# Graph convolutions as (adj h) W instead of adj (h W), with hidden layers kept node by node

### What is the reference?

```python
# x (16, 512, 256), adj (16, 512, 512), W (256, 256), b (256)
def gcn(h, W, b):
    support = jnp.einsum('bnf,fh->bnh', h, W)
    return jnp.einsum('bnm,bmh->bnh', adj, support) + b
h = relu(gcn(x, W1, b1))
h = relu(gcn(h, W2, b2))
h = gcn(h, W3, b3)
return layernorm(x + h, axis=-1)      # eps 1e-5
```

### What does the change do?

All three layers multiply by adj first. The aggregates take h with nodes on partitions as the stationary operand and give (adj h) with features on partitions; the dense products take that as the stationary operand and give nodes on partitions again. The biases b1 and b2 are then rows, equal on all partitions, and VectorE adds them in PSUM; ScalarE's single pass is ReLU into hi, and VectorE's lo pass takes max(z, 0) - hi. The TensorE step now reaches over three graphs, b, b+1 and b+2, and all aggregates share the two banks acc_a. The engines' orders are new. GpSimd adds b3 to x two graphs ahead. The last graph keeps its old order in layers 2 and 3 (h W first).

```diff
-        b1_col = sb("b1_col", [P, FT])
+        b_rows = sb("b_rows", [P, 2, F])
...
+        acc_d = [[bank(f"acc_d{p}{k}") for k in range(2)] for p in range(2)]
...
@@ sync
+            for layer, bias in enumerate((b1, b2)):
+                sp.dma_start(b_rows[:, layer], bias.partition_broadcast(P)).then_inc(bias_loaded, DMA)
...
@@ gpsimd
             def step(r, u, split):
-                bias_x(r, u)
                 if split:
                     lo_of_x(r, u + 2)
+                    bias_x(r, u + 2)
                 root(r, u, HALF_PARTS)
...
@@ tensor
+            def aggregate(hi, lo, s, free, count, done):
+                for f in range(FT):
+                    cols = slice(f * P, (f + 1) * P)
+                    pe.wait_ge(free, count + f + 1)
+                    for k in range(MT):
+                        mm = three_passes(acc_a[f][:], hi[:, k, cols], lo[:, k, cols],
+                                          adjT_hi[s][:, k], adjT_lo[s][:, k], k == 0, k == MT - 1)
+                    mm.then_inc(done, 1)
+            def aggregate1(r, u):
+                c = graph(r, u)
+                pe.wait_ge(x_lo_ready, c + 1)
+                pe.wait_ge(adjT_lo_ready, MT * (c + 1))
+                aggregate(x_hi, x_lo, u % SLOTS, ax2_lo_ready, 2 * (c - 1), ax1_done)
+            def aggregate2(r, u):
+                c = graph(r, u)
+                pe.wait_ge(h1_lo_ready, 2 * c + 2)
+                aggregate(h1_hi, h1_lo, u % SLOTS, ax3_lo_ready, 2 * (c - 1), ax2_done)
+            def aggregate3(r, u):
+                s, b = u % SLOTS, graph(r, u)
+                for f in range(FT):
+                    cols = slice(f * P, (f + 1) * P)
+                    for k in range(MT):
+                        if f == 0 and k % PER_BANK == 0:
+                            pe.wait_ge(h2_lo_ready, 2 * b + k // PER_BANK + 1)
+                        mm = three_passes(acc_a[f][:], h2_hi[:, k, cols], h2_lo[:, k, cols],
+                                          adjT_hi[s][:, k], adjT_lo[s][:, k], k == 0, k == MT - 1)
+                    mm.then_inc(ax3_done, 1)
+            def dense(accs, layer, axT_hi, axT_lo, ax_lo_ready, done, c):
+                for h, acc in enumerate(accs):
+                    for n in range(h * PER_BANK, (h + 1) * PER_BANK):
+                        cols = slice(n * P, (n + 1) * P)
+                        at = n % PER_BANK * F
+                        for k in range(FT):
+                            if n == 0:
+                                pe.wait_ge(ax_lo_ready, 2 * c + k + 1)
+                            mm = three_passes(acc[:, at:at + F], axT_hi[:, k, cols], axT_lo[:, k, cols],
+                                              w_hi[:, layer, k], w_lo[:, layer, k], k == 0, k == FT - 1)
+                    mm.then_inc(done, 1)
...
             def step(r, u):
-                aggregate(r, u + 1)
-                hidden2(r, u)
+                dense2(r, u)
                 dense1(r, u + 1)
-                support3(r, u, SPREAD)
-                support2(r, u + 1)
-                output(r, u, HALF_PARTS)
+                aggregate3(r, u)
+                aggregate2(r, u + 1)
+                dense3(r, u)
+                aggregate1(r, u + 2)
...
@@ scalar
-            def step(r, u, ahead, turning):
+            def step(r, u, turning):
                 b = graph(r, u)
-                if ahead:
-                    ax(b + 1)
+                h2(b)
+                h1(b + 1)
                 if turning:
                     hi_of_turn(r, u + 2, 0)
                     hi_of_turn(r, u + 2, 1)
-                h2(b)
-                if ahead:
-                    h1(b + 1)
-                s3(b)
-                if ahead:
-                    s2(b + 1)
+                ax3(b, 0)
                 if turning:
                     hi_of_turn(r, u + 2, 2)
                     hi_of_turn(r, u + 2, 3)
+                ax3(b, 1)
+                ax2(b + 1, 0)
+                ax2(b + 1, 1)
+                if turning:
+                    ax1(b + 2, 0)
+                    ax1(b + 2, 1)
...
@@ vector
+            def relu_lo_of(lo, acc, hi, hi_ready, lo_ready, c, half):
+                dve.wait_ge(hi_ready, 2 * c + half + 1)
+                nc.vector.scalar_tensor_tensor(lo[half], acc[half][:], 0.0, hi[half].bitcast(F32), ALU.max,
+                                               ALU.subtract).then_inc(lo_ready, 1)
+            def bias_of(acc, layer, done, biased, c, half):
+                z = acc[half][:].rearrange("p (t f) -> p t f", f=F)
+                dve.wait_ge(done, 2 * c + half + 1)
+                nc.vector.tensor_tensor(z, z, b_rows[:, layer].unsqueeze(1).broadcast_to([P, PER_BANK, F]), ALU.add
+                                        ).then_inc(biased, 1)
...
-            def step(r, u, turning):
+            def step(r, u):
                 b = graph(r, u)
-                ax(b + 1)
-                if turning:
-                    turn_pair(r, u + 2, 0)
-                h2(b)
-                h1(b + 1)
-                if turning:
-                    hi_of_x(r, u + 2)
-                s3(b)
-                s2(b + 1)
-                if turning:
-                    turn_pair(r, u + 2, 2)
+                z2(b, 0)
+                hi_of_x(r, u + 2)
+                h2(b, 0)
+                z2(b, 1)
+                turn(r, u + 2, 0)
+                h2(b, 1)
+                z1(b + 1, 0)
+                turn(r, u + 2, 1)
+                h1(b + 1, 0)
+                z1(b + 1, 1)
+                lo_of_turn(r, u + 2, 0)
+                h1(b + 1, 1)
+                lo_of_turn(r, u + 2, 1)
+                ax3(b, 0)
+                turn_pair(r, u + 2, 2)
+                ax3(b, 1)
+                ax2(b + 1, 0)
+                ax2(b + 1, 1)
                 dve.wait_ge(x_biased, b + 1)
                 add(r, u, HALF_PARTS)
+                ax1(b + 2, 0)
                 scale(r, u, HALF_PARTS, mean)
+                ax1(b + 2, 1)
```

More of the change, by code:

```diff
@@ L93, in gcn_resnorm @@
         x_lo = sb("x_lo", [P, MT, F], F32R)
[L94 to L97, removed]
+        ax1T_hi = sb("ax1T_hi", [P, FT, N], F32R)
+        ax1T_lo = sb("ax1T_lo", [P, FT, N], F32R)
+        ax2T_hi = sb("ax2T_hi", [P, FT, N], F32R)
+        ax2T_lo = sb("ax2T_lo", [P, FT, N], F32R)
+        ax3T_hi = sb("ax3T_hi", [P, FT, N], F32R)
+        ax3T_lo = sb("ax3T_lo", [P, FT, N], F32R)
+        h1_hi = sb("h1_hi", [P, MT, F], F32R)
+        h1_lo = sb("h1_lo", [P, MT, F], F32R)
+        h2_hi = sb("h2_hi", [P, MT, F], F32R)
+        h2_lo = sb("h2_lo", [P, MT, F], F32R)
         h2T_hi = sb("h2T_hi", [P, FT, N], F32R)
         h2T_lo = sb("h2T_lo", [P, FT, N], F32R)
-        s2_hi = sb("s2_hi", [P, MT, F], F32R)
-        s2_lo = sb("s2_lo", [P, MT, F], F32R)
         s3_hi = sb("s3_hi", [P, MT, F], F32R)
@@ L117, in gcn_resnorm @@
         acc_a = [bank(f"acc_a{k}") for k in range(2)]
[L118 to L124, removed]
+        acc_d = [[bank(f"acc_d{p}{k}") for k in range(2)] for p in range(2)]
+        first_turned = turned + acc_d[0]
+        HALF_PARTS = [(i, range(i * PER_BANK, (i + 1) * PER_BANK), acc_d[0][i]) for i in range(HALVES)]
+        LAST_PARTS = [(i, range(i, i + 1), acc)
+                      for i, acc in enumerate([acc_d[1][0], turned[0], turned[1], acc_d[1][1]])]
         tile_loaded = [sem(f"tile_loaded{t}") for t in range(MT)]
@@ L223, in _ @@
             load_x(0, 2)
+            sp.dma_start(b2_col[:], b2.rearrange("(t p) -> p t", p=P), allow_slow_non_contiguous=True
+                         ).then_inc(bias_loaded, DMA)
             with rounds(ENGINE.SP) as r:
@@ L275, in _ @@
                                         ).then_inc(x_tile_lo_ready if t < MT - 1 else x_lo_ready, 1)
+            lo_of_x(0, 1)
             pool.wait_ge(b3_loaded, DMA)
-            lo_of_x(0, 1)
+            bias_x(0, 0)
+            bias_x(0, 1)
             with rounds(ENGINE.Pool) as r:
@@ L311, in turn_second, with aggregate_first @@
                 mm.then_inc(turn_done, 1)
[L313 to L318, removed]
+            def aggregate_first():
                 for k in range(MT):
-                    if first_graph and k < MT - 1:
+                    if k < MT - 1:
                         pe.wait_ge(x_tile_lo_ready, k + 1)
-                    elif first_graph:
+                    else:
@@ L323, in aggregate @@
                         pe.wait_ge(x_lo_ready, 1)
                     x_k = [(x_hi[:, k, f * P:(f + 1) * P], x_lo[:, k, f * P:(f + 1) * P]) for f in range(FT)]
-                    pe.wait_ge(adjT_hi_ready, MT * c + k + 1)
+                    pe.wait_ge(adjT_hi_ready, k + 1)
                     if k < MT - 1:
                         for acc, (hi, lo) in zip(acc_a, x_k):
-                            nc.tensor.matmul(acc[:], hi, adjT_hi[s][:, k], start=k == 0, stop=False)
-                            nc.tensor.matmul(acc[:], lo, adjT_hi[s][:, k], start=False, stop=False)
```

(230 more changed lines are left out.)

30 lines of the change are left out of this document (15 added, 15 removed).

### Where does the old version spend its time?

The page is one execution under the profiler, slowest core; times in us unless marked ns, Lnnn a source line. Parts: engine busy times, 40 slices in busy tenths (PEclk is TensorE's granted clock), DMA queues, the critical chain, the costliest instruction groups (busy, mean ns, idle before and its releaser), DMA issues.

```text
span 422.3 us, 6953 instructions
## 1 busy us (share of the span) xinstructions
PE 412.9 (98%) x2533; PEld 369.8 (88%) x2533; DVE 308.7 (73%) x653; ACT 173.8 (41%) x292; POOL 102.6 (24%) x76
## 2 busy tenths in 40 slices
PE   7999999999999999999999999999999999999993
PEld 4888989898898989989898898989989898898993
DVE  3645877959688695877959687795977869685557
ACT  3536263262624516263352625426163451625230
POOL 3131222323023232212323122232302223122022
PEclk9999999999999999999999999999999999999999
DMA  7895055190824919055290924819073391101002
GB/s 232 225 156 60 2 140 60 53 146 25 148 26 116 82 50 148 6 142 52 78 121 25 156 18 124 74 50 149 25 137 38 102 100 41 59 2 50 2 2 100
DMA packets 135805, 35.06 MB, mean 83 GB/s; under 512 B 117104, under 2 KB 134768, under 8 KB 135792
## 3 DMA queue, kind: packets, MB, share of 16 engines
q1 hardware_dynamic: 135648, 34.74, 46.6%
q10 hardware_dynamic: 144, 0.13, 0.1%
HBM read 26.48 MB, written 8.39 MB: 83 GB/s over the span
## 4 chain that ended last, share of the span: by engine, by line
PE 94%; DVE 2%; DMA 1%; ACT 0%; issue 0%; SPq 0%; POOL 0%; DVEq 0%
PE acc_b L290 10%; PE acc_b L292 10%; PE acc_c L290 10%; PE acc_b L291 10%; PE acc_c L291 10%; PE acc_c L292 10%; PE acc_a L328 5%; PE acc_a L292 5%; PE acc_a L291 5%; PE acc_a L290 5%; PE acc_a L329 5%; PE acc_a L332 5%; DMA x_rows<-in_x 1%; DVE y L652 1%; DVE stats L638 0%
## 5 line engine op out<-in xcount | busy, mean ns | idle before, releaser
L240 POOL TENSOR_TENSOR x_lo<-x_rows,x_hi 128x1024 fp32r<-128x1024 f32 x15 | 36.1, 2406 | 161.6 <-DVE x_hi L598 152.5
L290 PE MATMUL acc_c<-s_hi,adjT_hi 128*128 128x256 f32 x248 | 70.3, 283 | 0.2 <-DVE s_lo L571 0.2
L292 PE MATMUL acc_c<-s_hi,adjT_lo 128*128 128x256 f32 x248 | 70.2, 283 | 0.0
L291 PE MATMUL acc_c<-s_lo,adjT_hi 128*128 128x256 f32 x248 | 70.2, 283 | 0.0
L476 ACT ACTIVATE axT_hi<-acc_a 128x512 fp32r<-128x512 f32 x32 | 19.2, 599 | 108.1 <-PE acc_a L292 106.8
L255 POOL TENSOR_TENSOR rstd<-var_eps,minus_half 128x2 f32<-128x2 f32 (+1 forms) x34 | 24.9, 732 | 147.8 <-DVE var_eps L626 143.5
L469 ACT ACTIVATE adjT_hi<-turned 128x512 fp32r<-128x512 f32 x62 | 36.7, 600 | 56.0 <-DVE turned L554 50.4
L652 DVE TENSOR_SCALAR y<-y,mean,rstd 128x256 f32<-128x256 f32 x60 | 50.9, 891 | 4.7 <-POOL rstd L255 4.7
L292 PE MATMUL acc_b<-adjT_hi,s_lo 128*128 128x512 f32 x128 | 49.9, 390 | 0.0
L290 PE MATMUL acc_b<-adjT_hi,s_hi 128*128 128x512 f32 x128 | 49.8, 389 | 0.0
L291 PE MATMUL acc_b<-adjT_lo,s_hi 128*128 128x512 f32 x128 | 49.8, 389 | 0.0
(11 more groups left out here) (83 smaller groups left out, 970.3 us busy)
## 6 DMA issues: line engine op xcount, KB each, us to landing
adj_raw<-in_adj SPq DMA_DIRECT2D x60, 256.0 KB, 6.0
out_y<-y SPq DMA_DIRECT2D x31, 256.0 KB, 2.2
x_rows<-in_x SPq DMA_DIRECT2D x15, 512.0 KB, 3.5
adj_raw<-in_adj SPq DMA_DIRECT2D x1, 1024.0 KB, 8.0
w_raw<-in_W SPq DMA_DIRECT2D x3, 256.0 KB, 4.6
x_rows<-in_x SPq DMA_DIRECT2D x4, 128.0 KB, 4.6
b_rows<-in_b SPq DMA_DIRECT2D x1, 512.0 KB, 11.8
out_y<-y SPq DMA_DIRECT2D x1, 128.0 KB, 2.3
```

Of the source, the lines that this page charges most:

```text
L240: nc.gpsimd.tensor_tensor(x_lo[:], x_rows[s][:], x_hi[:].bitcast(F32), ALU.subtract).then_inc(x_lo_ready, 1)
L290: nc.tensor.matmul(acc, st_hi, mv_hi, start=start, stop=False)
L291: nc.tensor.matmul(acc, st_hi, mv_lo, start=False, stop=False)
L292: return nc.tensor.matmul(acc, st_lo, mv_hi, start=False, stop=stop)
```

### What were the times without the change?

| what | value |
|---|---|
| time, median of 3 | 424.42 us (424.29 to 424.79) |
| time of the profiled execution's span | 422.3 us |
| TensorE matmuls busy | 412.9 us (98%), 2533 of them |
| VectorE busy | 308.7 us (73%), 653 instructions |
| ScalarE busy | 173.8 us (41%) |
| GpSimd busy | 102.6 us (24%) |
| chain that ended last | PE 94%, DVE 2%, DMA 1% |

### What did the forecast say?

TensorE was taken to bound the kernel: 424.4 us plus 14 x 1.35 = 19 us of waits, less 2 us of narrower work, perhaps nothing net at the ends, gave 441 us, stated as 440 us; range 429 to 446 us.

### What happened to the run time?

Slower: a run takes 18.0% more time than it did.

The changed kernel takes 500.87 us (median of 4 runs, 499.03 to 503.97) against 424.61 us of the kernel before (4 runs): a ratio of 1.1804, 95% interval 1.178 to 1.1829. That is 76.3 us slower; the forecast was 440 us.

The account below looks back on a forecast made before the run.

Parts of the forecast that it names:

- the waits of aggregate2: In each step TensorE waits for VectorE's low halves of ax3: about 1.35 us per step, 19 us over 14 steps.
- the other hand-overs: Hand-overs between engines in a step, other than ax3's low halves to aggregate2: claimed to have slack, so no wait.
- the rival case: VectorE's chains run 1.4 us shorter per step, TensorE never waits, kernel about 422.5 us; chance of faster 0.13.
- each further pass in line: On VectorE, one subtraction alone takes 0.69 us; the next in line was claimed to add about 0.62 us.
- The narrower work: TensorE's matmuls per graph go from 60 wide, 96 narrow to 72 and 72: about 2 us back over 14 steps.
- the ends: Work ahead of and behind the 14 full steps: claimed to make perhaps nothing net.

### Why was the prediction wrong?

**The main cause is one that it left out: the load of x comes late, and VectorE's queue stops for it.** In the changed kernel VectorE copies x for the graph after next (the copy x_hi) as the second operation of its step; before, it stood in the middle. That x is loaded into rows freed by an earlier graph, and the load is issued only when that graph's stores have landed: scaling, then a store of 2.28 us, then a load of 4.00 us, which in the step looked at ends 6.7 us after TensorE's step began. The queue is served in order, so the copy waited 4.5 us, and with it the hidden layer's low half that TensorE needed next, though its inputs were ready. Over the kernel the copy waited 55.5 us; in the steps of the kernel before it never waited. With the load of x issued ahead of the stores, and the computation unchanged, the kernel took 444.06 us in place of 500.87 us: 56.8 of the 76.3 us lost. With the load left late and only the copy moved back behind the first layer's low halves it took 449.90 us. Two different repairs of the same wait give nearly the same, so this is shown.

**The step that failed** is the claim that, apart from the waits of aggregate2 (the second layer's product with adj), "the other hand-overs have slack by the same reckoning". The reckoning followed TensorE, ScalarE and VectorE and began each step with x at hand; it had no line for the DMA, and so put the wait for x at nothing, where it measured 55.5 us. The pieces were in the trace of the kernel before: the stores issued at 203.56 us, the load of x at 208.91 us, and the copy of x as late as 215.75 us, in the middle of a step.

**The wait was dearer than its length at TensorE.** TensorE stood still for some 2.5 us in the step looked at, and its granted clock then fell from 1.00 to 0.50, that is from 2.4 to 1.2 GHz, for about 3.4 us; ten matmuls took 3.98 us where 2.3 us were usual. The Trainium skill names these two levels in TensorE: Matmul & The Clock Gate, section What's actually happening; the 0.50 and 1.00 of the trace agree. This made 1.7 us of the 30.65 us step. In the steps of the changed kernel the clock fell so twelve times, about 20 us in all by an estimate from that 1.7 us; with the load early it never did in the steps, and the mean granted clock rose from 0.953 to 0.991.

**What the prediction said of VectorE's bias additions held.** A hidden layer now takes a longer relay: TensorE, VectorE for the bias, ScalarE for the hi part, VectorE for the lo part. The forecast was that aggregate2 would wait 0.9 us for its first bank and 0.5 us for its second, 1.35 us a step in sum, and a kernel of about 441 us. With x out of the way the waits were 0.9 and 0.25 us, a step took 26.2 us, and the kernel 444.06 us. Leaving out the bias additions as well took it to 425.36 us, so with x early they and the relay through them cost 18.7 us, where the forecast had 19 us. So the rival case, in which VectorE's chains run short enough for TensorE never to wait, did not come about. That 18.7 and 19 us agree so closely is in part luck: the waits themselves came to 1.15 us a step. One reading was slightly off and too small to matter: it counted 0.62 us for each further pass in line, where its own rows give 1.29 - 0.69 = 0.60 us.

**The two costs do not add.** The four kernels, with the mean of 13 steps:

| load of x | VectorE's bias additions | time | mean step |
|---|---|---|---|
| late | in place (the change) | 500.87 us | 30.9 us |
| early | in place | 444.06 us | 26.2 us |
| late | left out | 457.50 us | 27.6 us |
| early | left out | 425.36 us | 24.8 us |

Alone, the late load costs 32.1 us and the additions 18.7 us; together they cost 75.5 us. On top of the other, the late load costs 56.8 us and the additions 43.4 us. The reason is read from the traces: the way from the copy of x through two aggregates, a dense product, the norm, the store and the load to the next copy is a closed loop, and with x late that loop is the step. In the step looked at it is 1.35 us from the copy to the first aggregate, 15.88 us to the first addition of y, 5.30 us to the scaling and 7.60 us to the next copy. Everything on it counts, the relay waits (1.4 us there) and the half clock (1.7 us there) too. Without the additions the relay waits are gone, and the half clock comes five times in place of twelve. Why it comes less often stays open: in that kernel a standstill of 1.85 us was followed by it and one of 1.87 us was not.

**The narrower work was right in sign and too small, the ends weren't nothing.** The forecast gave 2 us back for 24 narrow matmuls turned into 12 wide ones per graph, and nothing at the ends. With both costs removed, a step took 24.80 us instead of 25.17 us, some 5 us over the 14 steps, but the first addition of y came 6.4 us later, at 53.8 us instead of 47.4 us. So even without its two costs the new order gained nothing: 425.36 against 424.11 us.

### What carries over to other kernels?

When a new order moves an operation to an earlier place in an in-order queue, go back over all that this operation waits for, the DMAs and what their issue waits for, before reckoning with the engines alone. Follow the loop of a reused buffer (last read, store, load, first use) over the border of the step: once it is longer than the work of a step, it is the step, and every wait on it counts. An operation with inputs long ready is best placed where its engine would wait for another. With the load early, the copy of x stood in such a gap; with the load late and the copy moved out of it, the wait behind it grew from 0.73 to 1.33 us a step and the kernel took 5.8 us more. To price two changes that may share a loop, run each alone and both together, as the table above does.

### What did the hardware show that was not expected?

In the step shown the granted clock of TensorE halved soon after a standstill of 2.4 us (the listed idle time), with TensorE busy without a gap in the 15 us ahead of it, and stayed low for some eight matmuls; over the whole kernel it was 0.953, against 0.991 without these standstills. With the load of x early, waits of 0.72 to 0.74 us before aggregate2 left it at 1.00 in all steps, and so did waits of 1.33 us with the copy moved. In between the length alone did not decide: in the kernel without the bias additions and with x late, the clock fell after a standstill of 1.85 us (at 230.28 us) and stayed at 1.00 after one of 1.87 us (at 149.61 us).
